# Slot attention's scan: the turn of the scores, the exps and pair 0 each take another place in their engines' order

### Which function is being tuned?

```python
def step(carry, xs):
    Sk, Sv = carry
    q_t, k_t, v_t, w_t, g_t, b_t = xs
    gt = jnp.exp(g_t)
    bw = b_t[:, :, None] * w_t
    Sk = Sk * gt[:, :, None, :] + k_t[..., :, None] * bw[:, :, None, :]
    Sv = Sv * gt[..., None] + bw[..., None] * v_t[:, :, None, :]
    s = jnp.einsum('bhd,bhdm->bhm', q_t, Sk) * SCALE
    a = jax.nn.softmax(s, axis=-1)
    o_t = jnp.einsum('bhm,bhmd->bhd', a, Sv)
    return ((Sk, Sv), o_t)
(_, _), o = jax.lax.scan(step, (Sk0, Sv0), (tm(q), tm(k), tm(v), tm(w), tm(g), tm(beta)))
```

### What was edited?

Three orders change. On TensorE the outputs of `old` are cut into heads 0, 1 and heads 2, 3, and the turn of `mid`'s scores goes between them. On ScalarE the exps of `mid` go in front of the copy of `new`'s first turned keys. On TensorE and VectorE pair 0 of `mid` goes in front of score 0 of `new` (on TensorE also in front of the turn of the state's keys). No instruction is added or removed.

```diff
@@ -694,17 +694,18 @@
                         pe.wait_ge(chain_v[b], order(CHAIN_V, g, c, l - 1 if l > 1 else "slots"))
                         pair_product(b, c, ("pair", l), pair_tiles(b, c, l))
 
-                    def outputs(b, c):
+                    def outputs(b, c, heads):
                         pe.wait_ge(used[b], order(PRODUCTS, g, c, ("pair", LEVELS - 1)))
                         pe.wait_ge(assembled[b], g * CH + c + 1)
                         if c:
                             pe.wait_ge(chain_s[b], order(CHAIN_S, g, c, 1, LEVELS - 1))
-                        for h in range(HG):
+                        for h in heads:
                             out = b3(k.bank[4 * b + 3])[:, h]
                             if c:
                                 nc.tensor.matmul(out, S[b][:, h], KV[b][:, h, P:], start=True, stop=False)
                             last = nc.tensor.matmul(out, PT[b][:, h], kv[:, b, c, h, P:], start=(c == 0), stop=True)
-                        last.then_inc(paired[b], 1)
+                        if heads[-1] == HG - 1:
+                            last.then_inc(paired[b], 1)
 
                     def state(b, c, half):
                         what = f"state {half}"
@@ -718,9 +719,11 @@
                     for s in range(B * CH + 2):
                         old, mid, new = in_flight(s)
                         if old:
-                            outputs(*old)
+                            outputs(*old, (0, 1))
                         if mid:
                             turn_scores(*mid)
+                        if old:
+                            outputs(*old, (2, 3))
                         if new:
                             turn_decayed(*new, 1)
                             key_scores(s, *new)
@@ -736,8 +739,10 @@
                             own_pair(*mid)
                         if new:
                             own_score(*new)
-                            if new[1]:
-                                turn_state_keys(new[0], new[1] - 1)
+                        if mid:
+                            pair(*mid, 0)
+                        if new and new[1]:
+                            turn_state_keys(new[0], new[1] - 1)
                         for l in range(LEVELS):
                             if new:
                                 score(*new, l)
@@ -745,7 +750,7 @@
                                     turn_decayed(*new, l + AHEAD)
                                 if l == LEVELS - 1 and new[1]:
                                     state_score(*new)
-                            if mid:
+                            if mid and l:
                                 pair(*mid, l)
 
             @block.scalar
@@ -880,11 +885,10 @@
                         old, mid, new = in_flight(s)
                         if old:
                             keep_out(*old)
-                        if new:
-                            keep_decayed(*new, 1)
                         if mid:
                             exps(*mid)
                         if new:
+                            keep_decayed(*new, 1)
                             keep_decayed(*new, 2)
                         if old and old[1] == 0:
                             keep_state(*old, 0)
@@ -1185,9 +1189,11 @@
                         if mid:
                             own_pair(*mid)
                         for l in range(LEVELS):
+                            if mid and l == 0:
+                                pair(*mid, l)
                             if new:
                                 score(*new, l)
-                            if mid:
+                            if mid and l:
                                 pair(*mid, l)
                         if new and new[1]:
                             state_score(*new)
```

### What did one profiled run look like?

The page is one execution under the profiler, slowest core; times in us unless marked ns, Lnnn a source line. Parts: engine busy times, 40 slices in busy tenths (PEclk is TensorE's granted clock), DMA queues, the critical chain, the costliest instruction groups (busy, mean ns, idle before and its releaser), DMA issues. The chain is left out here.

```text
span 2871.2 us, 50901 instructions
## 1 busy us (share of the span) xinstructions
PE 2417.7 (84%) x18448; PEld 1657.8 (58%) x18448; DVE 1727.8 (60%) x3474; ACT 1184.5 (41%) x2881; POOL 1053.2 (37%) x1265
## 2 busy tenths in 40 slices
PE   6888788887888878888747999998889959999989
PEld 3477644776447764477634666666533436666675
DVE  4766676666766667667535676651357546766612
ACT  3644345443454434544313444431115425444401
POOL 0167611676116761167503444420030024444400
PEclk9999989999999999999878999998889979999989
DMA  2100001000010000000012000000100030000000
GB/s 50 41 2 2 2 15 33 2 2 2 15 34 2 2 2 15 15 2 3 2 47 64 17 16 16 5 6 0 46 0 1 1 104 18 16 16 11 5 1 15
DMA packets 74983, 46.64 MB, mean 16 GB/s; under 512 B 27416, under 2 KB 68256, under 8 KB 74400
## 3 DMA queue, kind: packets, MB, share of 16 engines
q1 hardware_dynamic: 74784, 43.95, 5.5%
HBM read 42.89 MB, written 1.05 MB: 15 GB/s over the span
## 5 line engine op out<-in xcount | busy, mean ns | idle before, releaser
L1448 POOL TENSOR_TENSOR rot<-q_plain,ropes 128x512 f32<-128x512 f32 x66 | 83.6, 1266 | 704.6 <-ACT q_plain L1470 704.6
L1045 DVE SCALAR_TENSOR_TENSOR work<-four,taps_g,work 128x511 f32<-128x511 f32 (+2 forms) x384 | 284.2, 747 | 92.0 <-ACT work L789 81.9
L554 PE MATMUL four<-xT,wring 128*128 128x512 f32 x512 | 259.9, 635 | 7.0 <-DMA wring<-in_Ww_dram 4.9
L1419 DVE TENSOR_REDUCE nmaxf<-four 128x1 f32<-128x512 f32 (+3 forms) x256 | 125.8, 491 | 163.1 <-PE four L1345 159.3
L1488 ACT ACTIVATE pr<-four,nmaxf 128x512 f32<-128x512 f32 (+3 forms) x256 | 134.0, 526 | 175.7 <-DVE nmaxf L1419 172.5
L1343 PE MATMUL four<-rot,rot 128*128 128x512 f32 (+3 forms) x512 | 188.3, 463 | 10.8 <-ACT oT L1283 5.6
L1451 POOL TENSOR_TENSOR rpart<-q_plain,ropes 64x512 f32<-64x512 f32 x132 | 167.3, 1267 | 10.4
L789 ACT ACTIVATE work<-four,taps_g 128x512 f32<-128x512 f32 x128 | 88.1, 688 | 180.6 <-PE four L554 180.3
L952 POOL TENSOR_TENSOR work<-work 128x256 f32<-128x256 f32 x184 | 123.4, 670 | 95.2 <-PE bank L641 46.9
L961 POOL TENSOR_TENSOR work<-work 128x256 f32<-128x256 f32 x184 | 141.6, 769 | 38.0 <-DVE work L1099 10.9
L554 PEld LDWEIGHTS four<-xT,wring 128*128 128x128 f32 x512 | 99.3, 206 | 95.8 <-issue 86.8
(11 more groups left out here) (275 smaller groups left out, 5688.3 us busy)
## 6 DMA issues: line engine op xcount, KB each, us to landing
wqkv<-in_f_wq_dram SPq DMA_DIRECT2D x34, 128.0 KB, 2.2
wqkv<-in_f_wk_dram SPq DMA_DIRECT2D x34, 128.0 KB, 2.3
wqkv<-in_f_wv_dram SPq DMA_DIRECT2D x34, 128.0 KB, 2.3
wo<-in_f_wo_dram SPq DMA_DIRECT2D x2, 2048.0 KB, 11.4
we<-in_f_we_dram SPq DMA_DIRECT2D x4, 1024.0 KB
wring<-in_Ww_dram SPq DMA_DIRECT2D x4, 512.0 KB, 4.0
wring<-in_Wk_dram SPq DMA_DIRECT2D x4, 512.0 KB, 4.0
wring<-in_Wv_dram SPq DMA_DIRECT2D x4, 512.0 KB, 3.7
```

The source lines that it names most:

```text
L554: last = nc.tensor.matmul(k.bank[i % 3][:], wring[n % 2][:, c, h * P:(h + 1) * P], k.xT[:, c, b * T:(b + 1) * T], start=(c == 0), stop=(c ...
L1045: ins = nc.vector.scalar_tensor_tensor(out=cbuf[i % 4][:, s:], in0=k.bank[i % 3][:, 0:T - s], scalar=taps_g[:, {"q": 0, "k": 1}.get(kind, ...
L1419: nc.vector.tensor_reduce(nmax[:, n:n + 1], k.bank[2 + i % 2][:, 0:(qt + 1) * P], AX.X, ALU.max, negate=True).then_inc(s_max, 1)
```

### What were the times without the change?

| what | value |
|---|---|
| time, median of 3 runs | 2870.08 us (2863.06 to 2870.54) |
| the profiled execution, its own time | 2872.95 us |
| the profiled execution, its span | 2871.2 us |
| busy in the span: TensorE matmul (PE) | 2417.7 us, 84% |
| busy: VectorE (DVE) | 1727.8 us, 60% |
| busy: ScalarE (ACT) | 1184.5 us, 41% |
| busy: GpSimd (POOL) | 1053.2 us, 37% |

### What was expected?

No engine was taken as full: the end moves with when TensorE can turn the slots' weights. 24 x 0.7 = +17 us, less 3 us of gains, sum +14 us: predicted 2884 us, range 2866 to 2895.

### What happened to the run time?

New time over old: 1.0083, so slower.

The changed kernel takes 2893.55 us (median of 5, 2891.15 to 2899.23) against 2870.54 us for the kernel before (median of 5, 2863.06 to 2877.10): a ratio of 1.0083, 95% interval 1.0061 to 1.0105. It is 23 us slower.

The account below looks back on a forecast made before the run.

Parts of the forecast that it names:

- the chain: Outputs to TensorE's next turn: output copy 0.44 us later, exps 0.8 earlier, copy of turned keys 1 behind them, turn 0.9 late.
- the size of the loss in a slot: Turn of the slots' weights on TensorE: 0.19 us of idle, so about 0.7 us later; 24 x 0.7 = +17 us.
- The gains: Slot without new keys gains about 0.45 us, four times, and small gains elsewhere: together -3 us.
- small gains elsewhere: Unspecified places outside the slot without new keys; together with that slot's gain, -3 us.
- its data is ready earlier: Turn of the slots on TensorE: comes about 0.7 us later although its data is ready earlier.
- another way: Late copy absorbed, slots' turn waiting for weights 0.8 us earlier: 24 x 0.8 = 19 us gained, 2851 us; faster 0.17.
- Pair 0: GpSimd: decay starts about 1.2 us earlier, but the next decay waits for turned key 4; nothing gained.

### Why the kernel got slower, and where the prediction was right and where not

**The main cause.** On ScalarE the exps now stand in front of the copy of the new chunk's first turned keys. TensorE turns all tiles of a sequence through one PSUM bank, so its next turn, of the second decayed keys (keys 2), waits for that copy: it starts 5.25 us after the slot's outputs began instead of 4.26. The state products and the turn of the softmax weights (called the slots' turn below) stand behind it in TensorE's order, so the weights are turned at 7.44 us instead of 6.48, and a steady slot (slots 4 to 7 of a group) takes 27.00 us instead of 26.04. No turn waited for a copy before; now this one waits 24.7 us in all in the 24 slots that have state products, and they lost 25.3 us. With ScalarE's order alone put back, the kernel took 2867.18 us, 0.9992 of before (0.9978 to 1.0006). With that order alone in the kernel before, it took 2910.54 us, 1.0124 of before.

The Trainium skill, Perfetto Trace Analysis, section "Tensor Engine Instruction (MATMUL, LD_WEIGHTS)", says that ScalarE, VectorE and GpSimd are strict first in, first out, and that TensorE's reordering is limited: it can pull weight loads ahead of matmuls in flight. By that rule neither the copy nor the state products pass an instruction that waits; the trace agrees: the copy, whose keys were turned by 295.57, began at 296.80 behind the last exp, and TensorE left the state products standing through a wait of 0.95 us.

**Up to the late turn, the chain was forecast rightly.** The prediction was 2884 us, 2866 to 2895, slower; the measured 2893.55 us lie near the end of that range. It had the output copy later by 0.44 us, the exps earlier by 0.8, the copy of keys behind them and so the turn of keys 2 about 0.9 us late. Measured in a steady slot: 0.43 later, 0.82 earlier, 0.99 late. Behind it the slots' turn, forecast about 0.7 us late, came 0.96 us late.

**What failed: the size of the loss in a slot.** The prediction had 0.7 us for each slot with state products: it took 0.19 us off the 0.9, because the weight load of the slots' turn had been idle that long. That idle was no slack. In the kernel before, the slots' turn began 1.73 us after the first state product (291.28 to 293.01), and in the changed one as well (298.01 to 299.74): the matmul stood behind the state products in both, so their whole delay went through. Each of the four steady slots lost 0.95 or 0.96 us, not 0.7. The first two slots with state products lost more still, 1.10 and 1.52 us in the first group, about as much as keys 2 were turned late there (1.12 and 1.55 us). In the second of them the scores cannot be turned earlier (1.04 us after the outputs began, 1.03 before): their turn, now inside the outputs, waits 0.32 us for them, the output copy comes 0.98 us later (2.17 us after the outputs begin, against 1.20), and the exps begin only 0.18 us earlier. Over the four groups the 24 slots lost 25.3 us, not 17.

**The gains were smaller.** The prediction took 3 us off for the slot without new keys and for small gains elsewhere. That slot gained 0.37, 0.13, 0.38 and 0.37 us in the four groups, 1.25 us together; in it VectorE has no masks to make, and the weights were ready 5.56 us after the outputs instead of 5.93. None of the 24 slots with state products gained anything. So the slots cost 25.3 - 1.25 = 24 us, against the 23 of the medians and the 14 forecast.

**What also failed: "its data is ready earlier".** The prediction said that the weights would be ready sooner and only their turn late. They were ready 0.13 us later, 6.50 us after the outputs instead of 6.37. VectorE inverts the sums behind the masks of the new keys, and these wait for key scores that themselves wait for the later output copy. With the copy put back, the sums were in at 291.41 and VectorE began to invert them at 291.59, after its masks. So in the slots with new keys the 0.82 us that the exps gained had no way to the end. The prediction also named another way: the late copy absorbed, the slots' turn waiting for weights that come 0.8 us earlier, 2851 us. With the state products put ahead of the turn of keys 2, a steady slot was just that case: the exps began at 3.12 us instead of 3.93, the turn of keys 2 no longer waited for the copy, and the slots' turn waited for the weights (0.33 us). But the weights were ready at 6.50 us, no earlier than before (6.37), and the slot took 26.19 us: nothing was gained.

**Pair 0: right.** Moving pair 0 (the first level of token pairs) ahead was forecast to bring nothing, as GpSimd would decay it 1.2 us earlier and then wait for turned keys 4. With this move alone the kernel took 2871.35 us, 1.0004 of before (0.9990 to 1.0017), and GpSimd's wait grew from 0.62 to 1.90 us.

**Order against lateness.** In the changed kernel with the state products put ahead of the waiting turn, the steady slot came back to 26.19 us with keys 2 turned even later. So the loss in a steady slot was what stood behind the waiting turn, not the late keys. The whole kernel took 2882.85 us, 1.0033 of before: in the first two slots with state products of each group ScalarE also copies the state, and those copies stand behind the late copy of keys 2.

### What carries over to other kernels?

Before an instruction is moved ahead on one engine, ask what the one that it passes releases: here a 0.60 us copy held a bank for which another engine's whole queue waited. An idle time in front of a weight load, here 0.19 us, need not be slack of its matmul; compare the starts of the matmuls. And an earlier result is worth only as much as the next engine in the chain is free to take it: VectorE was at its masks.

### What did the runs show of the hardware?

TensorE's granted clock falls to its lower level (0.50, 1.2 GHz) in slot 1 of every group, before and after the change, following a stretch in which TensorE had little or nothing to do. Some windows of the kernel before (length, TensorE's busy time, granted clock; then DMA):

```profile
161.30:163.30 2.00, 0.00 (x0) 1.00 0.00 0
...
165.30:167.30 2.00, 2.00 (x40) 0.54 0.00 0
...
183.42:338.60 155.18, 132.24 (x2136) 1.00 0.01 2
...
344.60:360.40 15.80, 6.66 (x220) 0.50 0.01 2
```

and of the kernel after:

```profile
160.90:162.90 2.00, 0.34 (x3) 1.00 0.00 0
...
166.90:168.90 2.00, 2.00 (x40) 0.50 0.00 0
...
184.66:346.30 161.64, 132.99 (x2136) 1.00 0.01 2
```

How long it lasts differs from group to group, in both kernels: from the maximum to the outputs, slot 1 of the kernel before takes 23.94 us at a mean clock of 0.93 in the first group and 25.22 us at 0.86 in the second. The clock is at 0.50 again in the thinly filled end of a scan (344.60 to 360.40 before), and the time between two scans differs too (177.3 to 180.9 us before, 175.5 to 181.3 after). In slots 2 to 7 it is 1.00 in both kernels. That is why these slots, and not the whole span, show the change best.
